# The scoring vector that VectorE multiplies by is read from PSUM instead of SBUF

### Which function is being tuned?

```python
scores = jnp.einsum('bsd,d->bs', x, W[0]) + b[0]
block_scores = scores.reshape(B, n_blocks, BLOCK)        # BLOCK = 128, n_blocks = 2
_, top_idx = jax.lax.top_k(block_scores, TOP_K)          # TOP_K = 16
selected_tokens = jnp.take_along_axis(x, sel_idx[:, :, None], axis=1)
...
h = h + attn(layernorm(h))        # retention, 8 heads of 16
h = h + ffn(layernorm(h))         # 8 experts of width 512, the best two for each token
```

### What was edited?

VectorE copies the scoring vector once into the first 128 columns of `pscore`. Its fused multiply-and-sum reads that copy instead of the one in SBUF for the first half and for the first six chunks of the second half. The two chunks that are scored in steps 0 and 1 still read the SBUF copy. Since TensorE writes `pscore` from step 0 on, it now waits in step 0, ahead of its first retention scores, until VectorE has scored 11 chunks (five of the first half, six of the second). GpSimd's products and the split of the chunks stay as they are.

```diff
             dve.wait_ge(s_x0, 32)
+            tokw_ps = pscore[:, 0, 0, 0:D]
+            nc.vector.tensor_copy(tokw_ps, tokw[:, :]).then_inc(s_tokps, 1)
+            dve.wait_ge(s_tokps, 1)
...
-            def scores(chunks):
+            def scores(chunks, weight):
...
                         last = nc.vector.tensor_tensor_reduce(
-                            out=row, in0=row, in1=tokw[:, :],
+                            out=row, in0=row, in1=weight,
...
-                    scores(chunks_of(1, 0)[6:7] if i == 0 else chunks_of(1, 0)[7:])
+                    scores(chunks_of(1, 0)[6:7] if i == 0 else chunks_of(1, 0)[7:], tokw[:, :])
...
-                    scores(chunks_of(1, 0)[1:3] if i == -2 else chunks_of(1, 0)[3:6])
-
-            scores(chunks_of(0, 0))
+                    scores(chunks_of(1, 0)[1:3] if i == -2 else chunks_of(1, 0)[3:6], tokw_ps)
+
+            scores(chunks_of(0, 0), tokw_ps)
             select(0)
             prepare()
-            scores(chunks_of(1, 0)[0:1])
+            scores(chunks_of(1, 0)[0:1], tokw_ps)
...
                     if here(i - 1):
                         pe.wait_ge(s_prob, i * GT)
+                    if isinstance(i, int) and i == 0:
+                        pe.wait_ge(s_score, len(chunks_of(0, 0)) + 6)
                     scores(i, 0)
```

More of the change, by code:

```diff
@@ L238, in program @@
         s_scoreA, s_prod, s_zero = sem("s_scoreA"), sem("s_prod"), sem("s_zero")
+        s_tokps = sem("s_tokw_psum")
         s_stat1, s_rs1, s_nm1, s_ln = sem("s_stat1"), sem("s_rs1"), sem("s_nm1"), sem("s_ln")
```

### What does the profiler show before the change?

One profiled execution on the slowest core, in us unless ns is written; L12 is line 12 of the kernel. 1 busy time (PEld: TensorE's weight loads), 2 busy tenths in 40 slices (PEclk: granted clock), 3 DMA queues, 4 the chain that ended last, 5 costly groups with the idle time before them and its releaser, 6 DMA issues.

```text
span 515.9 us, 10995 instructions
## 1 busy us (share of the span) xinstructions
PE 301.5 (58%) x2520; PEld 251.8 (49%) x2521; DVE 292.2 (57%) x1333; ACT 250.8 (49%) x718; POOL 269.9 (52%) x311
## 2 busy tenths in 40 slices
PE   0000249771867768774331299999999999930000
PEld 0000125451745646654230299999999999920000
DVE  0998896847387787765425433333333333307882
ACT  0370133341655755451430277766776777624551
POOL 3433523088238558646775345555555465545653
PEclk9999987876788789665555599999999999975555
DMA  6978790011001001000011212222121222127211
GB/s 251 342 300 314 283 309 15 9 34 50 2 1 41 15 26 37 22 28 31 26 42 62 68 47 56 58 58 61 52 62 54 56 62 61 47 82 216 91 50 51
DMA packets 35161, 44.81 MB, mean 87 GB/s; under 512 B 5632, under 2 KB 29357, under 8 KB 33087
## 3 DMA queue, kind: packets, MB, share of 16 engines
q1 hardware_dynamic: 28080, 33.39, 19.7%
q0 software_dynamic: 5344, 10.57, 6.3%
q10 hardware_dynamic: 1710, 0.57, 0.5%
HBM read 33.34 MB, written 11.62 MB: 87 GB/s over the span
## 4 chain that ended last, share of the span: by engine, by line
PE 36%; DVE 17%; POOL 17%; issue 13%; DMA 7%; ACT 4%; DVEq 3%; SPq 1%; POOLq 0%; ACTq 0%
PE pscore L1171 15%; PE bank L1159 13%; DVE xring L716 7%; POOL routed L402 5%; POOL hsel L394 5%; POOL rstd L382 3%; PE pscore L1169 2%; PE bank L1014 2%; DVE prob L777 2%; DMA xring<-x 2%; DMA routed<-xrow,pos 2%; PE bank L1151 2%; DMA hsel<-x,index 1%; DVE stats L744 1%; POOL normw L427 1%
## 5 line engine op out<-in xcount | busy, mean ns | idle before, releaser
L461 POOL DMA_INDIRECT pairs<-yslot,dest x71 | 77.1, 1085 | 39.5 <-issue 37.4
L617 ACT ACTIVATE hid<-bank,w_now 128x128 f32<-128x128 f32 x284 | 80.9, 368 | 28.6 <-PE bank L1159 28.6
L1171 PE MATMUL pscore<-w_s,hid 128*128 x568 | 82.3, 288 | 0.0
L1159 PE MATMUL bank<-xT,w_now 128*128 128x128 f32 x568 | 76.9, 280 | 0.0
L402 POOL DMA_INDIRECT routed<-xrow,pos x64 | 62.8, 982 | 22.5 <-issue 17.5
L1171 PEld LDWEIGHTS pscore<-w_s,hid 128*128 128x128 f32 x568 | 68.8, 191 | 4.7
L1159 PEld LDWEIGHTS bank<-xT,w_now 128*128 128x128 f32 x568 | 70.7, 196 | 0.0
L716 DVE CUSTOM_DVE_ANT_0 xring<-xring,tokw 128x128 f32<-128x128 f32 x208 | 55.3, 330 | 11.7 <-DMA xring<-x 11.7
L943 DVE COPY w_now<-w_s 128x516 f32 x71 | 30.5, 429 | 45.3 <-issue 45.3
L382 POOL TENSOR_TENSOR rstd<-var,halves 128x4 f32<-128x4 f32 (+1 forms) x24 | 30.6, 1275 | 40.5 <-DVE var L879 23.9
L957 DVE COPY yslot<-pscore 128x128 f32<-128x128 f32 x71 | 20.7, 291 | 51.6 <-PE pscore L1171 51.6
(11 more groups left out here) (171 smaller groups left out, 603.3 us busy)
## 6 DMA issues: line engine op xcount, KB each, us to landing
xring<-x SPq DMA_DIRECT2D x16, 1024.0 KB, 7.6
xin<-routed SPq DMA_DIRECT2D x71, 65.0 KB, 1.8
w_s<-L_ffn_W SPq DMA_DIRECT2D x16, 256.0 KB, 6.3
xring<-pairs SPq DMA_DIRECT2D x8, 512.0 KB, 4.9
out<-prob SPq DMA_DIRECT2D x8, 256.0 KB, 2.3
pairs<-yslot,dest POOLq DMA_INDIRECT x71, 2.4
routed<-xrow,pos POOLq DMA_INDIRECT x64, 2.3
cst<-consts SPq DMA_DIRECT2D x1, 712.0 KB, 12.8
```

The source lines that it names most:

```text
L461: nc.gpsimd.indirect_dma_start(out=pairs, out_offset=bass.IndirectOffsetOnAxis(ap=dest[:, u:u + 1], axis=0), in_=yslot[:, u, :], in_offset ...
L617: nc.scalar.activation(hid[:, u % 2, c, :], bank[2 + u % 2][:, c * P:(c + 1) * P], ACT.Gelu_apprx_tanh, bias=w1_now[:, u % 2, HID + c:HID ...
L1159: last = pe.matmul(bank[2 + u % 2][:, c * P:(c + 1) * P], w1_now[:, u % 2, c * P:(c + 1) * P], xT[:, u % 2, :], start=True, stop=True)
L1171: last = pe.matmul(dst, hid[:, u % 2, c, :], w2_s[:, ds(e, 1), c, :].rearrange("p a d -> p (a d)"), start=False, stop=(c == HC - 1))
```

### How fast was the old version?

| what | us |
|---|---|
| time, median of 3 (lowest to highest) | 519.52 (518.69 to 520.95) |
| span of the profiled execution | 515.9 |
| VectorE busy | 292.2 (57%) |
| TensorE matmul busy | 301.5 (58%) |
| GpSimd busy | 269.9 (52%) |
| ScalarE busy | 250.8 (49%) |
| scoring on VectorE (L716), 208 instruction records | 55.3 busy, from 11.8 to 92.1 |
| load of one chunk, issue to landing, median | 7.6 |

### What happened to the run time?

The edit hardly moved the run time (+0.39%).

| what | before | after |
|---|---|---|
| time, median of 20 executions each (us) | 518.63 (516.24 to 520.95) | 520.78 (518.95 to 523.08) |
| ratio after to before, 95% interval | | 1.0039 (1.0025 to 1.0054) |
| span of the profiled execution (us) | 515.9 | 519.0 |
| VectorE busy (us) | 292.2 | 282.2 |
| selection of the first half starts (us) | 39.50 | 38.30 |

What follows compares the result with a forecast made beforehand. It took the chain of waits to run through the end of VectorE's first-half scoring, with chunk 7 held by ScalarE's order of work. 519.5 - 1.3 gained + 2.3 for TensorE's new wait = 520.5 us, range 517.5 to 523.3.

Steps and rivals of the forecast that it cites:

- the stalls would go: VectorE's first-half scoring: with one operand in PSUM, two stalls and one of 2 us go, about 10.5 us of VectorE's time.
- little of the 10.55 us of stalls would arrive: End of first-half scoring: chunk 7's buffer is free only near 30.5 us, so the last tokens end near 38.2.
- a wide span: Load time of chunk 7: at least 3.4 us, at most the median 7.6; landing put near 34.8 us.
- the sum: Whole kernel: 519.5 - 1.3 + 2.3 = 520.5 us.
- The gain, put at 1.3 us: End of first-half scoring: the last 16 tokens, at 0.21 us each, end near 38.2 us, 1.3 us gained.
- the rival by which the gain is lost again in the gathers: First half: earlier gathers only wait longer behind chunk loads, 2.3 us stands alone, 521.8 us; no separate chance, slower overall 0.26.
- The forecast of the wait: Step 0, before VectorE's product at 72.42: VectorE waits for TensorE's first retention scores, 2.06 us, with semaphores 2.3.

### Why was the prediction right, and how far its sum fell short?

**The main cause of the slowdown is the wait that TensorE got in step 0.** It makes TensorE's first retention scores, which used to be made while VectorE was scoring, stand between VectorE's last fused operation and its first product; VectorE idles 2.29 us there. The price of the wait in time was measured three times, as a difference of ratios to the kernel before. Added alone to the kernel before, it cost 0.38%, 2.0 us. In the changed kernel it cost 1.0039 - 0.9980 = 0.59%, about 3.1 us (against a kernel with the vector in a PSUM bank that needs no wait). With the weight loads moved from ScalarE to SyncE as well, it cost 0.9985 - 0.9922 = 0.63%, about 3.3 us, over two chips. The intervals of these ratios are 0.15 to 0.2% each way, and those of their differences wider; by the quotients of the medians the three are 1.4, 3.6 and 2.5 us. So the three are not told apart, but each is above zero.

**That the stalls would go was right.** The prediction read VectorE's two operations of 4.6 us, and one of 2.2, as standing still beside GpSimd's products, while both engines read two operands in SBUF. With one operand in PSUM the longest was 0.29 us, and GpSimd's products stayed at 4.50 us. The Trainium skill, on the page "SBUF — State Buffer", section "Who interferes with whom", says that a VectorE instruction with two SBUF inputs contends with a GpSimd instruction that reads SBUF, and one with at most one such input, outside the two-port modes, does not; these traces agree (4.64 us against at most 0.29 us beside the same product).

**That little of the 10.55 us of stalls would arrive was right, in mechanism and size.** The forecast was that chunk 7 lands near 34.8 us and the scoring of the first half ends near 38.2, because ScalarE issues 14 weight loads ahead of its sums of chunk 2 and so holds the ring buffer that chunk 7 needs. Chunk 7 came at 34.84 us, and the selection started at 38.30 instead of 39.50. That the landing agrees to 0.04 us is luck: it was picked from a wide span, ScalarE was done with chunk 2 about 0.5 us sooner than forecast (30.0 against 30.5), and the load took 4.82 us, about 0.5 more than the pick left for it. In the chain of the kernel after:

```profile
25.19 4.79 ACT xring L519 x32
30.00 4.82 DMA xring<-x
```

The lower bound of that span, 3.4 us from a best rate of 310 GB/s, was misread (the page's best slice has 342, which gives 3.1), without effect on the sum. When the loads were issued by SyncE instead, selection started at 35.06 us; the same move in the kernel before, where the stalls still held VectorE, left it at 39.43.

**The gain, put at 1.3 us, was right to within what can be measured.** With the operand in PSUM and no added wait the kernel took 0.9980 of before, 1.0 us less, with an interval that reaches from 2.2 us less to no change.

**As a change, the sum was too small by half, and part of the agreement is luck.** It had 1.0 us, 2.3 for the wait less 1.3 gained; measured are 2.0 us (1.3 to 2.8). The times, 520.5 forecast and 520.78 measured, agree better only because the kernel before, timed more often, came down from 519.52 to 518.63. The 2.0 us are nearer to the 2.3 of the rival by which the gain is lost again in the gathers. The traces speak against that rival: of the 1.2 us by which the selection came earlier, 1.1 were still there when VectorE's scoring before step 0 ended.

**Which term was short is not shown.** The forecast of the wait had TensorE's scores (2.06 us) and semaphores, added once ahead of VectorE's first product, and there the gap was indeed 2.29 us. In time, all three measured prices agree with 2.3 us within their intervals, as the gain does with 1.3. One part that the forecast left out shows in the trace of the kernel with the wait alone: TensorE's value and gate projections stood before VectorE's first product in time and now follow the late scores, another 2.00 + 0.54 us and more on the chain. There the second product of step 0 started 3.36 us later than before (84.14 against 80.78), after 2.75 us at the first. In the profile of the kernel after, it was only 0.84 us later (81.62 us), after 1.28 at the first, so this part does not show in every execution; how much it makes up was not isolated.

**Where the two profiles part is not where the cause lies.** GpSimd makes one product of the same shape in each of the eight groups of tokens. Its rows in three of them, first of the kernel before, then of the kernel after:

```profile
102.62 1.26 POOL L427 TENSOR_TENSOR normw<-normed,gnw 128x512 f32<-128x512 f32 x1 [11.91 <-DVE normed L790]
...
171.80 1.27 POOL L427 TENSOR_TENSOR normw<-normed,gnw 128x512 f32<-128x512 f32 x1 [4.27 <-DVE normed L790]
...
249.92 1.26 POOL L427 TENSOR_TENSOR normw<-normed,gnw 128x512 f32<-128x512 f32 x1
```

```profile
102.95 1.27 POOL L428 TENSOR_TENSOR normw<-normed,gnw 128x512 f32<-128x512 f32 x1 [11.28 <-DVE normed L794]
...
173.76 1.27 POOL L428 TENSOR_TENSOR normw<-normed,gnw 128x512 f32<-128x512 f32 x1 [5.60 <-DVE normed L794]
...
251.28 1.27 POOL L428 TENSOR_TENSOR normw<-normed,gnw 128x512 f32<-128x512 f32 x1
```

The kernel after is 0.33 us behind at the first row, 1.96 at the second, 1.36 at the third, and its span is 3.1 us longer, though the code of that stretch is the same. The granted TensorE clock differs there (0.77 of full speed before and 0.59 after, from 145 to 160 us), and single executions of one kernel spread over 4 to 5 us. A reader who followed only this pair would put the loss behind 103 us. The kernel with the wait alone was 2.95 us behind at the first of these rows, and ended with a span 1.8 us longer. Only the medians of many executions, with the wait and without it, settle the cause; whether part of its price comes by way of the later clock was not separated.

### What carries over to other kernels?

When a VectorE operation is many times longer than its neighbours for exactly as long as a GpSimd operation runs, moving one of its SBUF operands to PSUM can end the stall; but look first at what holds the stage next, here a ring buffer kept by another engine's order of work, or the freed time turns into a wait for a load. Choose the PSUM bank by who writes it next: here the copy showed no cost in a bank whose next writer already waits for this engine, and in one that its next writer used to fill ahead of time the wait cost about 2 to 3 us, more than the gain of about 1. When two limits lie close together, test their removal together too: alone they changed the time by 0.04% (the weight loads moved off ScalarE) and 0.2% (the operand in PSUM, without the wait), neither clear of the noise, together by 0.8%.

### What did the runs show of the hardware that was not expected?

The same sixteen TensorE records of the first retention scores took 1.15 us in the kernel before and 2.09 us in the kernel after and in the five other kernels that were run. The granted clock does not sort them: the column shows 1.00 of full speed (the 2.4 GHz level) beside the 1.15 us of the kernel before, and beside the 2.09 us of all the others but one. In that one, with the change and the weight loads moved to SyncE, it shows 0.50 (the 1.2 GHz level) from 68 to 72 us, beside the same 2.09. In the kernel before and in the one with the vector in a PSUM bank that needs no wait, the engine had idled the same 1.45 us ahead of these records, with the column at 1.00 from 60 to 72 us in both. What makes the difference no run isolated.

Issuing the same 14 weight loads took ScalarE about 8 us in the kernel after, from 17.21 to 25.14, while it also ended its sums of chunk 0, and SyncE 14.5 us where they were moved to it, from 5.53 to 20.07, while the first five chunk loads were coming in. Some single issues took over 2 us there, in the timeline of the kernel with the change and the loads moved:

```profile
5.53 0.61 SPq L345 DMA_DIRECT2D wq_s<-L_attn_W_Q  x1
...
7.91 2.09 SPq L345 DMA_DIRECT2D wvg<-L_attn_W_G  x1
...
13.59 2.12 SPq L345 DMA_DIRECT2D outg<-L_ffn_out_g  x1
...
16.23 2.21 SPq L345 DMA_DIRECT2D lng<-L_ffn_ln_g  x1
```
